# A masked convolution: the order of the first and second mask, the weights' low parts on GpSimd, and copies without a wait for the margins

**Profiler page.** One profiled execution on the slowest core, in us unless ns is written; L12 is line 12 of the kernel. 1 busy time (PEld: TensorE's weight loads), 2 busy tenths in 40 slices (PEclk: granted clock), 3 DMA queues, 4 the chain that ended last, 5 costly groups with the idle time before them and its releaser, 6 DMA issues. The chain is left out here.

```text
span 3546.0 us, 44002 instructions
## 1 busy us (share of the span) xinstructions
PE 2969.1 (84%) x16555; PEld 1932.0 (54%) x16555; DVE 2257.6 (64%) x3442; ACT 1209.4 (34%) x1770; POOL 1377.3 (39%) x1303
## 2 busy tenths in 40 slices
PE   5688888888888888886985585799999999999997
PEld 3377776767777777773654363244444444444445
DVE  4656666656666656566957776566666666666644
ACT  4011111111111111114534353555455455554444
POOL 2377777777777777765962201000000000000000
PEclk8888788888787888887997797699999999999998
DMA  4653333333333333330003011000000000000004
GB/s 126 136 148 104 105 105 105 104 105 104 104 105 104 105 104 105 105 90 10 0 0 64 0 32 28 1 1 1 1 1 1 1 1 1 1 1 1 1 1 104
DMA packets 147448, 196.07 MB, mean 55 GB/s; under 512 B 93540, under 2 KB 106822, under 8 KB 146823
## 3 DMA queue, kind: packets, MB, share of 16 engines
q0 software_dynamic: 55296, 151.07, 14.5%
q1 hardware_dynamic: 92039, 43.43, 5.2%
HBM read 172.90 MB, written 21.50 MB: 55 GB/s over the span
## 5 line engine op out<-in xcount | busy, mean ns | idle before, releaser
L657 POOL DMA_INDIRECT g_corners<-corner_table,g_index x1152 | 1096.0, 951 | 439.0 <-issue 350.6
L823 PE MATMUL g_turned<-ident,g_weighted 128*128 128x128 f32 (+1 forms) x5120 | 804.5, 329 | 156.0 <-DVE g_weighted L674 156.0
L823 PEld LDWEIGHTS g_turned<-ident,g_weighted 128*128 128x128 f32 (+1 forms) x5120 | 771.5, 232 | 224.3 <-DVE g_weighted L674 184.8
L2235 DVE TENSOR_REDUCE a_piece_max<-a_pieces 128x1 f32<-128x1024 f32 x492 | 602.0, 1224 | 360.6 <-PE a_pieces L2054 358.1
L2203 ACT ACTIVATE a_probs<-a_scores 128x1024 f32<-128x1024 f32 x512 | 503.5, 1021 | 582.3 <-PE a_scores L2130 581.7
L674 DVE TENSOR_TENSOR g_weighted<-g_corners,g_weight_now 128x2304 f32<-128x2304 f32 x128 | 327.0, 2554 | 301.3 <-DMA g_corners<-corner_table,g_index 288.6
L2086 PE MATMUL a_outs<-a_probs,a_value 128*64 128x512 f32 x2048 | 496.9, 606 | 0.0
L874 ACT ACTIVATE g_sample_t<-g_turned 128x512 f32<-128x512 f32 x128 | 76.4, 597 | 945.6 <-PE g_turned L823 945.6
L2040 POOL COPY a_value<-layer_normed 128x1008 f32<-128x1008 f32 x8 | 8.2, 1027 | 975.0 <-PE a_outs L2086 956.0
L2127 PE MATMUL a_scores<-a_query_hh,a_key 128*128 128x512 f32 x1024 | 317.9, 430 | 3.8 <-DVE a_query_hh L2246 1.9
L831 PE MATMUL g_product<-g_w_conv,g_sample_t 128*128 128x64 f32 (+1 forms) x1280 | 187.8, 284 | 107.6 <-ACT g_sample_t L876 107.6
(11 more groups left out here) (362 smaller groups left out, 3334.0 us busy)
## 6 DMA issues: line engine op xcount, KB each, us to landing
g_corners<-corner_table,g_index POOLq DMA_INDIRECT x1152, 2.7
corner_table<-deform_normed SPq DMA_DIRECT2D x256, 64.0 KB, 1.8
e_w<-in_L_ffn_weight_dram SPq DMA_DIRECT2D x3, 2080.0 KB
load_x<-in_x_dram SPq DMA_DIRECT2D x4, 1024.0 KB, 7.4
out_dram<-layer_normed SPq DMA_DIRECT2D x16, 256.0 KB, 2.1
e_sel<-in_sel_dram SPq DMA_DIRECT2D x3, 512.0 KB
w_proj<-in_proj_dram SPq DMA_DIRECT2D x1, 768.0 KB, 4.5
c_blocks<-in_conv_w_dram SPq DMA_DIRECT2D x1, 576.0 KB
```

What stands on the lines that cost most here:

```text
L657: pool.indirect_dma_start(corners[r][:, t].rearrange("p k c -> p (k c)"), None, rows[s], bass.IndirectOffsetOnAxis(ap=index_now[r][:, t:t ...
L823: mm = pe.matmul(turned[0:part, h * P:(h + 1) * P], weighted[s % 2][:, n, at], k.ident[:], start=(n == 0), stop=(n == 3))
L2235: dve.tensor_reduce(piece_max[:, a, h:h + 1], banks.rearrange("p e q -> p (e q)"), AX_X, ALU.max, negate=True).then_inc(done, 1)
```

**Timings so far.**

- median of three runs: 3547.49 us (3546.19 to 3550.55)
- profiled execution, its time / its span: 3547.87 us / 3546.0 us
- busy: TensorE / VectorE / ScalarE / GpSimd: 2969.1 / 2257.6 / 1209.4 / 1377.3 us
- the changed stage, from its first sum to its last matmuls: about 1944 to 2104 us of the span
- 1950 to 1992 us: TensorE / VectorE / ScalarE / GpSimd busy; granted clock: 9.82 / 35.26 / 19.92 / 14.51 us; 0.50
- 1992 to 2024 us: the same: 25.15 / 18.77 / 7.15 / 0.00 us; 0.85
- 2036 to 2104 us: the same: 61.60 / 50.56 / 32.41 / 0.00 us; 0.95

**Reference program.**

```python
def _tile_mask(x):
    N, C, H, W = x.shape
    xb = jnp.abs(x).reshape(N, C, H // TILE, TILE, W // TILE, TILE)
    active = xb.max(axis=(1, 3, 5)) > THRESHOLD
    m = jnp.repeat(jnp.repeat(active, TILE, axis=1), TILE, axis=2)
    return m[:, None, :, :].astype(x.dtype)
x_sp = x * _tile_mask(x)          # TILE = 32, THRESHOLD = 1e-06
y = jax.lax.conv_general_dilated(x_sp, weight, window_strides=(1, 1), padding=((1, 1), (1, 1)), dimension_numbers=('NCHW', 'OIHW', 'NCHW'))
return y + bias[None, :, None, None]
...
x = x + _L2_conv_ref(_ln_c(x), L2_conv_weight, L2_conv_bias)
```

**Change tried.** VectorE's two subtractions for the weights' low parts move to GpSimd, between its centring of groups 3 and 4. VectorE's reciprocal and scaling of the maxima for the first mask move ahead of the sum of group 4, the steps of the first mask each come one sum earlier, and the sum of group 7 follows the first scaled group. For the second pair the maxima, the reciprocal and their scaling move from after batch 0 to before it, the tile maxima from the end of batch 1 to its start, and the mask's making and applying to the start of batch 2; TensorE spreads it within batch 3, ahead of that batch's second convolution. ScalarE's `high` copies no longer wait for the margins (TensorE's own wait for them before the first convolution stays).

```diff
--- before.py
+++ after.py
@@ -108,11 +108,13 @@
         for g in range(GROUPS):
             sum_group(dve, g)
 
+    def centre_group(pool, g):
+        pool.wait_ge(mean_ready, g + 1)
+        pool.tensor_tensor(cols(n.centred, g), cols(k.X, g), spread(mean, g), ALU.subtract).then_inc(centred_ready, 1)
+
     def gpsimd_centre(pool):
         for g in range(GROUPS):
-            pool.wait_ge(mean_ready, g + 1)
-            pool.tensor_tensor(cols(n.centred, g), cols(k.X, g), spread(mean, g), ALU.subtract)\
-                .then_inc(centred_ready, 1)
+            centre_group(pool, g)
 
     def half_of(buf, h):
         return buf[:, h * HALF * GT:(h + 1) * HALF * GT]
@@ -190,7 +192,7 @@
 
     n.vector_sums, n.gpsimd_centre, n.scalar_squares = vector_sums, gpsimd_centre, scalar_squares
     n.vector_rstd, n.vector_scale, n.vector_normalise, n.wait_unit = vector_rstd, vector_scale, vector_normalise, wait_unit
-    n.average, n.square, n.deviations = average, square, deviations
+    n.average, n.square, n.deviations, n.centre_group = average, square, deviations, centre_group
     n.sum_group, n.variance, n.add_eps, n.invert, n.scale_group = sum_group, variance, add_eps, invert, scale_group
     return n
 
@@ -1611,7 +1613,17 @@
 
         @block.gpsimd
         def _(pool):
-            ln.gpsimd_centre(pool)
+            for g in range(4):
+                ln.centre_group(pool, g)
+            pool.wait_ge(weight_set, 2)
+            for i in range(2):
+                if i:
+                    pool.wait_ge(weight_low_set, 1)
+                pool.tensor_tensor(weight[half_rows(i), :, C:P], blocks[half_rows(i), :, half_rows(i)],
+                                   weight[half_rows(i), :, 0:C].bitcast(F32), ALU.subtract).then_inc(weight_low_set, 1)
+            pool.wait_ge(weight_low_set, 2)
+            for g in range(4, 8):
+                ln.centre_group(pool, g)
             for b in range(B):
                 for margin in (planes[:, b, :, 0:PADH:PADH - 1, :], planes[:, b, :, 1:1 + HH, 0:PADH:PADH - 1]):
                     pool.memset(margin.bitcast(F32), 0.0).then_inc(margins_set, 1)
@@ -1704,25 +1716,22 @@
             ln.variance(dve, 3)
             ln.add_eps(dve, 0)
             largest_of(0, 1)
+            ln.invert(dve, 0)
+            largest_scaled(0)
             ln.sum_group(dve, 4)
             dve.wait_ge(const_in, 48)
 
             dve.memset(bias[C:P, :], 0.0).then_inc(bias_set, 1)
-            dve.wait_ge(weight_set, 2)
-            for i in range(2):
-                dve.tensor_tensor(weight[half_rows(i), :, C:P], blocks[half_rows(i), :, half_rows(i)],
-                                  weight[half_rows(i), :, 0:C].bitcast(F32), ALU.subtract).then_inc(weight_low_set, 1)
-            ln.invert(dve, 0)
-            largest_scaled(0)
+            take_by_tile(0)
             ln.sum_group(dve, 5)
-            take_by_tile(0)
+            make_mask(0)
             ln.sum_group(dve, 6)
-            make_mask(0)
-            ln.sum_group(dve, 7)
             apply_mask(0)
             dve.wait_ge(masked, 1)
             for g in range(4):
                 ln.scale_group(dve, g)
+                if g == 0:
+                    ln.sum_group(dve, 7)
                 if g:
                     low(2 * g - 2)
                     low(2 * g - 1)
@@ -1731,24 +1740,22 @@
             for g in range(4, 8):
                 ln.variance(dve, g)
             ln.add_eps(dve, 1)
+            largest_of(1, 0)
+            largest_of(1, 1)
+            ln.invert(dve, 1)
+            largest_scaled(1)
             for b in range(BATCHES):
                 for u in units_in(b):
                     low(u)
-                if b == 3:
+                if b == 1:
+                    take_by_tile(1)
+                if b == 2:
+                    make_mask(1)
                     apply_mask(1)
                 halves(b)
                 centre(b)
                 if b:
                     variance(b - 1)
-                if b == 0:
-                    largest_of(1, 0)
-                    largest_of(1, 1)
-                    ln.invert(dve, 1)
-                    largest_scaled(1)
-                if b == 1:
-                    take_by_tile(1)
-                if b == 2:
-                    make_mask(1)
             variance(BATCHES - 1)
 
         @block.scalar
@@ -1789,7 +1796,6 @@
             for g in range(4, 8):
                 ln.average(act, g)
                 ln.square(act, g)
-            act.wait_ge(margins_set, 2 * B)
             for u in range(BANDS):
                 high(u)
             ln.deviations(act, 1)
@@ -1862,6 +1868,8 @@
                 convolve(2 * b)
                 if b:
                     turn_back(2 * b - 1)
+                if b == 3:
+                    spread_mask(1)
                 for u in units_in(b):
                     turn_unit(u)
                 convolve(2 * b + 1)
@@ -1870,8 +1878,6 @@
                     turn_largest(1)
                 if b == 2:
                     turn_by_tile(1)
-                if b == 3:
-                    spread_mask(1)
             turn_back(2 * BATCHES - 1)
```

**Outcome.** Run time stayed within half a per cent, down by 0.25%.

The changed kernel took 3538.59 us (median of 16 executions, 3531.89 us the fastest), the kernel before 3547.78 us (16 executions, 3544.65 to 3554.74). The ratio is 0.9975 with a 95% interval of 0.9966 to 0.9985: faster by about 9 us, with an interval of 5 to 12 us. Executions far above the others, two here of 4369 and 4470 us at granted clocks of 0.611 and 0.595 and one of 4493 us in a pair further down, are left out of every comparison. The profiled execution of the changed kernel is its fastest, 3531.89 us with a span of 3530.0 us.

The account below looks back on a forecast made before the run. The stage was taken as a relay between engines, bounded by the hand-overs TensorE waits for; 2.9 + 7.8 + 4.5 = 15.2 us, less about 0.7 us, gave 14.5 us and 3533.0 us, range 3528 to 3538.

Parts of the forecast that it names:

- the 4.5 us: Second pair's mask spread half a batch sooner: GpSimd's scaling runs under batches 2 and 3, away from low parts; about 4.5 us.
- the stage's sum: Masked convolution stage: 2.9 + 7.8 + 4.5 = 15.2 us, less about 0.7 us, taken as 14.5 us off the whole time.
- First convolution 2.9 us sooner: Start of stage: weights on idle GpSimd, squares end 1 to 2 us earlier, margin wait goes; 2.9 us.
- The way to a slower end that was feared: GpSimd writes the weights' rounded format slowly, 11 us per half; groups 4 to 7 17 us later, about 3550 us; slower 0.02.
- 5.6 us and 2.2 us: Second mask: maxima move into VectorE's idle time before batch 0; 5.6 us stop, about 2.2 us slow matmuls and transposes.
- 0.7 us taken off for centring hit in two batches: Deduction of about 0.7 us: centring now hit in two batches, and margins now running under the low parts.

Follow-up runs that it names:

- The first part alone: Changed kernel with the second pair's mask (take, make, apply, spread) back where it was: 3550.97 us against 3549.67 us for the kernel before, ratio 1.0004.
- the second part alone: Kernel before with only the second pair's mask placed where the changed kernel has it: 3541.41 us against 3549.67 us, ratio 0.9974.

**Why the prediction missed.**

What made the kernel faster is above all that TensorE no longer stops for the second pair's mask (the four images are worked on in two pairs and convolved in 16 batches, and the second pair's mask is made while the first pair is convolved). With that mask moved alone the whole kernel took 3541.41 us against 3549.67 us (ratio 0.9974, 0.9959 to 0.9989), and 8.8 us less than the kernel before at equal granted clock. The other part, the first mask, the weights and the margins, gave the rest: alone it took 3550.97 us, ratio 1.0004 (0.9989 to 1.002), which shows no gain, but at equal clock it was 3.1 us shorter. Cut down to the changed stage, with all other layers left out, the kernel took 202.94 us before and 189.90 us after; in the full traces the stage took 13.6 us less.

The prediction was a gain of 14.5 us, to 3533.0 us, with a range of 3528 to 3538. The median was 3538.59 us, just outside, and the gain 9 us. Two steps failed: the 4.5 us that GpSimd's scaling was to give by running away from the low parts, and the stage's sum taken one for one as the gain of the median. Step by step:

- First convolution 2.9 us sooner: 3.05 us (from 48.04 to 44.99 us after the stage's first sum). GpSimd took the weights in 2.87 us where it had been idle. The way to a slower end that was feared, 11 us for each half of the weights on GpSimd, did not appear: a half took 1.39 us, and no row had given the 11 us. The margins under the low parts cost nothing (2.86 us for four low parts, as before).
- 5.6 us and 2.2 us for TensorE's stop at the second pair's maxima and the slow matmuls behind it: the stop went, 5.62 to 0 us, and the nine matmuls went from 4.19 to 2.43 us. But in this pair of traces 1.34 us went the other way at the start, where the first eighteen matmuls took 7.20 us instead of 5.86; that cannot be put down to the change, as in other traces they took up to 7.25 us with the stage of before and as little as 6.08 us with the changed one. From the first matmul to the second convolution of batch 2 it was 22.09 us before (1992.18 to 2014.27) and 15.40 us after (1991.18 to 2006.58): 6.7 us gained rather than 7.8, and 0.55 us more in that second convolution itself, whose nine matmuls went from 3.00 to 2.45 us.
- 4.5 us, since with the mask spread half a batch sooner GpSimd's scaling would run away from VectorE's low parts (what is left of each value beside its rounded high part): this step failed. GpSimd still ran beside VectorE's centring, and TensorE, which waits for the low parts behind it, waited 2.06 us (before 1.80) and ran nine matmuls in 3.57 us (before 3.64); the wait ahead of the second pair, 3.43 us before, stayed at 3.41 us. The stretch from the second convolution of batch 2 to the second pair's first matmuls gained 3.8 us all the same (46.16 to 42.36 us). It came from the 0.55 us named above and from two waits that the prediction had not priced, both gone: 1.05 us for the tile maxima and 2.34 us for the mask. That this term came out near was luck; the reason given for it was wrong.
- 0.7 us taken off for centring hit in two batches: only batch 2 was hit (before it was batch 3), but harder. Its mean took 1.80 us instead of 0.17, the subtraction 2.35 instead of 0.69, and the variance's last step 1.15 instead of 0.17, together 4.3 us of VectorE more than undisturbed, against 2.5 us before (0.96 and 2.35 us for the mean and the subtraction).
- The stage's sum carried one for one into the median, with a range of 5 us to each side: this is where the number missed most. It rested on three executions of the kernel before that lay within 4.4 us. Over 63 executions that kernel took 3540.51 to 3559.71 us, and the changed one, over the 26 that are compared, 3530.68 to 3547.42 us; their medians are 3547.94 and 3538.23 us.

What the medians lack of the stage's gain follows the granted clock. Each time comes with the mean clock of its execution: at 0.875 the mean was 3545.74 us before (7 executions) and 3532.41 us after (3), 13.3 us apart; at 0.873 it was 3549.82 (5) and 3536.78 us (8), 13.0 us apart; at 0.870 it was 3556.29 (9) and 3545.89 us (5), 10.4 us apart. Over all clocks that both had the means are 9.8 to 14.3 us apart, and the changed kernel's executions are on average 12.3 us shorter than the mean of the kernel before at the same clock (25 executions). So the sum itself was 2.2 us too high. The mean clock of the executions that list it was 0.8732 before (47) and 0.8720 after (26), and in these lists 0.001 is worth about 2.1 us (before, 3556.29 at 0.870 to 3545.74 at 0.875, over five steps): 2.5 us more. The traces show layers where it arises: the sampling stage took 1485 to 1488 us, or 1494.3 and 1495.6 us at 0.79 (with the shorter form at 0.80), and lies ahead of the change; the last expert layer took 72.4 to 72.9 us at 0.90, or 77.0 to 78.2 us at 0.83.

That the other layers move by this much is shown. Why the changed kernel's executions had the lower clock on average stays open: it can be chance among 26 executions, or the shorter stage may shift where in the later layers the clock falls. The first part alone had 0.8714 (10 executions), the second part alone 0.8728 (10), which does not decide it. In the pair of kernels without the layers ahead of the stage, where the stage was 11.9 us shorter and the last expert layer 4.6 us longer, the times differed by 10.6 us; in the full traces the same layer was the shorter one after the change. That speaks against a fixed give-back, but does not exclude one on average.

The Trainium skill, "TensorE: Matmul & The Clock Gate", Part 1, says that the point at which the clock rises is run-variable, as the gate's watching runs free of the kernel's start. The traces agree: the first eighteen matmuls took 5.86, 6.18, 6.20 and 7.25 us in four traces in which the stage was that of the kernel before, and 6.08, 6.45, 6.75, 7.20 and 7.20 us in five with the changed stage.

**What to carry to other kernels.**

Where engines hand work on to each other, price every wait, not only the longest: here a stop of 5.62 us was seen, while two of 1.05 and 2.34 us in the same chain were overlooked and gave most of the 3.8 us behind it. Before a gain of 0.3% is forecast, take the spread of whole times from many executions with their granted clocks, compare executions of equal clock, and judge the change by its stage cut out alone, where 13 us are 6% instead of 0.4%. Moving work of GpSimd earlier moves its collision with VectorE along; look at which wait of TensorE it then ends up in.

**What the hardware showed unexpectedly.**

A VectorE instruction on 128 x 8 values took 1.80 us beside GpSimd's scaling, and 0.17 us without it; GpSimd's own four instructions grew from 7.49 to 7.94 us. The Trainium skill, "SBUF — State Buffer", Terms, calls the port pair that the two engines share an exclusive lock, held for a full instruction. The 1.80 us agree: a GpSimd scaling instruction lasts 7.94 / 4 = 2.0 us. Not every VectorE instruction was held: the two additions that take TensorE's result and the reduction that ran beside the same scaling took 0.68 and 0.69 us, as elsewhere.

A like wait shows in the weights' low parts. Before, VectorE's first subtraction took 0.75 us and the second, beside GpSimd's centring, 2.35 us; on GpSimd, with VectorE at other work, each took 1.39 us. So 2.87 us against 3.13 us for the pair does not make GpSimd the faster engine for it.

One and the same last expert layer took 72.7 us or 78.2 us, at granted clocks of 0.90 and 0.83, in profiles in which nothing in it had been changed; the sampling stage took 1485.1 us or 1495.6 us.
